# Score maxima over pairs of PSUM banks in a two-layer attention and expert kernel

### What does this kernel compute?

```python
xn = _layernorm(x)
x = x + _L0_attn_ref(xn, ...) + _L0_ffn_ref(xn, ...)   # rmsnorm on Q and K, gate; 16 experts of 64, top 2, and a shared expert
xn = _layernorm(x)
x = x + _L1_attn_ref(xn, ...) + _L1_ffn_ref(xn, ...)   # plain softmax attention; 8 experts of 352, top 2
# attention, per sequence and head:
energy = einsum('nhqd,nhkd->nhqk', q, k)               # 512 x 512
attn = softmax(energy / sqrt(8)); out = einsum('nhql,nhld->nhqd', attn, v)
```

### What was edited?

- M now fills two neighbouring, aligned banks (two matmuls of 512 columns, one semaphore), and one VectorE operation takes both maxima from them. The seven banks become one tensor; a bank pair is held by one stage, and at most two pairs are in work where three single banks were.
- For the first sequence the square (SQ) and the split into parts (PT) move from GpSimd to VectorE; its shared expert and BO come after its set-up; its set-up gets an earlier wanted moment. A ScalarE activation with the square root is put ahead of the first input.
- The scheduler plays with a distance of 0.4 us between the end of a task and its start on another engine, starts with the arrival of the inputs, and has changed durations and wanted moments for set-ups, routing and expert groups, so the orders of all engines change. A wait for AT's buffers and waits for both banks of a pair are added.

```diff
-SETUP = (-3.0, -0.4, 2.2, 3.4, 10.0, 10.6, 14.0, 17.5)
-ROUTE = (1.5, 4.6, 11.8, 18.2)
-GROUPS = ((3.2, 0.45), (6.8, 0.45), (13.6, 0.8), (20.0, 1.0))
+SETUP = (-10.02, -0.76, 2.81, 4.95, 9.87, 10.14, 14.3, 18.97)
+ROUTE = (0.88, 5.4, 11.8, 20.23)
+GROUPS = ((3.35, 0.47), (8.32, 0.46), (13.82, 1.1), (21.81, 1.0))
+SLACK = 0.4
...
-        put(4 * A + 0.3, "HAND", A)
+        put(4 * A + 0.6, "HAND", A)
         for g in range(G):
-            t = 4 * A + g
-            put(t - 1.75, "RF", A, g)
-            for u in range(HG * J):
-                put(t - 0.7 + u / 16, "M", A, g, u)
+            t = k = 4 * A + g
+            put(t - 1.75 if k else -7.5, "RF", A, g)
+            for u in range(HG * J // 2):
+                put(t - 0.7 + u / 8, "M", A, g, u)
...
-            put(t + 0.5, "BO", A)
-            put(t + 0.6, "SG", A)
-            put(t + 0.6, "SU", A)
-            put(t + 0.6, "GA", "SG", A)
-            put(t + 1.1, "SD", A)
+            later = t + 0.6 if A else -0.8
+            put(later - 0.1, "BO", A)
+            put(later, "SG", A)
+            put(later, "SU", A)
+            put(later, "GA", "SG", A)
+            put(later + 0.5, "SD", A)
...
+def parts_by(A):
+
+    return "POOL" if A else "DVE"
...
-AT_ONCE = {"M": 3, "E": 3}
+AT_ONCE = {"M": 2, "E": 3}
...
-            add(pool, ("SQ", A), 2.1, 2.2, (dve, ("QV", A, J - 1)), new and (pool, ("PT", A - 1, 1)))
-            add(dve, ("SS", A), 1.15, 1.25, (pool, ("SQ", A)), new and (dve, ("NM", A - 1)))
-            add(act, ("SS", A), 3.0, 3.1, (dve, ("SS", A)), new and (dve, ("NM", A - 1)))
-            add(dve, ("NM", A), 2.2, 2.3, (act, ("SS", A)))
+            square = pool if new else dve
+            add(square, ("SQ", A), 2.0, 2.1, (dve, ("QV", A, J - 1)), new and (parts_by(A - 1), ("PT", A - 1, 1)))
+            add(dve, ("SS", A), 1.4, 1.5, (square, ("SQ", A)), new and (dve, ("NM", A - 1)))
+            add(act, ("SS", A), 3.2 if new else 0.5, 3.3 if new else 0.6, (dve, ("SS", A)), new and (dve, ("NM", A - 1)))
+            add(dve, ("NM", A), 2.4, 2.5, (act, ("SS", A)))
...
-            add(pool, ("PT", A, a), 3.6, 3.7, (act, ("HI", A, a)), chain="PT")
-        add(sp, ("PW", A), 0.9, 4.0, (pool, ("PT", A, 0)), (pool, ("PT", A, 1)), chain="PW")
+            add(parts_by(A), ("PT", A, a), 3.7 if new else 2.1, 3.8 if new else 2.2, (act, ("HI", A, a)), chain="PT")
...
-            add(sp, ("RF", A, g), 3.4, 5.6, (sp, ("PW", A)), new and (pe, ("PV", A - 1, g, J - 1)), chain="RF")
-            for u in range(HG * J):
-                add(pe, ("M", A, g, u), 0.216, 0.45, u == 0 and (sp, ("RF", A, g)), chain="M")
-                add(dve, ("M", A, g, u), 0.62, 0.75, (pe, ("M", A, g, u)), chain="M")
-            add(pool, ("MP", A, g), 1.7, 1.75, (dve, ("M", A, g, HG * J - 1)), chain="MP")
+            add(sp, ("RF", A, g), 3.6, 6.0, (sp, ("PW", A)), new and (pe, ("PV", A - 1, g, J - 1)), chain="RF")
+            for u in range(HG * J // 2):
+                add(pe, ("M", A, g, u), 0.432, 0.66, u == 0 and (sp, ("RF", A, g)), chain="M")
+                add(dve, ("M", A, g, u), 1.15, 1.28, (pe, ("M", A, g, u)), chain="M")
+            add(pool, ("MP", A, g), 1.7, 1.75, (dve, ("M", A, g, HG * J // 2 - 1)), chain="MP")
...
-        add(dve, ("GA", *stage), 0.62, 0.75, (act, stage), (pe, stage), chain="gated")
+        add(dve, ("GA", *stage), 0.62, 0.75, (act, stage), (pe, stage), stage == ("SG", 0) and (dve, ("NM", 0)), chain="gated")
...
+    def places(kind):
+        width = WIDTH.get(kind, 1)
+        return [k for k in range(0, SLOTS - width + 1, width) if all(vacant[k:k + width])]
+
+    def choose(kind):
+
+        free = places(kind)
+        if WIDTH.get(kind, 1) == 1:
+            single = [k for k in free if k ^ 1 >= SLOTS or not vacant[k ^ 1]]
+            free = single or free
+        return free[0]
...
+                open_at[other] = max(open_at[other], task.end + (0.0 if other[0] == engine else SLACK))
...
+WIDTH = {"M": 2}
...
-        slot = [ctx.enter_context(nc.psum_tensor(f"slot{k}", [P, BANK], F32)) for k in range(SLOTS)]
+        banks = ctx.enter_context(nc.psum_tensor("banks", [P, SLOTS, BANK], F32))
+        slot = [banks[:, k, :] for k in range(SLOTS)]
...
-            if plan.nth[stage]:
-                eng.wait_ge(free[plan.ring[stage]], plan.nth[stage])
+            for old in sorted(plan.earlier[stage]):
+                eng.wait_ge(*emptied(old))
...
-                    h, j = g * HG + u // J, u % J
-                    nc.tensor.matmul(ps[:, 0:N], q_stack[0:STACK, h, j * P:(j + 1) * P], k_stack[0:STACK, h, :],
-                                     start=True, stop=True).then_inc(slot_full, 1)
+                    h = g * HG + u // 2
+                    for b in range(2):
+                        j = 2 * (u % 2) + b
+                        last = nc.tensor.matmul(slot[plan.ring[stage] + b], q_stack[0:STACK, h, j * P:(j + 1) * P],
+                                                k_stack[0:STACK, h, :], start=True, stop=True)
+                    last.then_inc(slot_full, 1)
...
+            sc.wait_ge(consts_set, 4)
+            nc.scalar.activation(warm[:], zeros[:, 0:1], ACT.Sqrt)
...
+                elif kind == "SQ":
+                    A = stage[1]
+                    for j in range(J):
+                        ve.wait_ge(*emptied(("QV", A, j)))
+                    nc.vector.tensor_tensor(squares[:].rearrange("p a t -> p (a t)"), qk_tok[:], qk_tok[:], ALU.mult)\
+                        .then_inc(sq_done, 1)
+                elif kind == "PT":
+                    A, a = stage[1:]
+                    ve.wait_ge(hi_done, 2 * A + a + 1)
+                    nc.vector.tensor_tensor(rest[:, a], qk[:, a], parts[:, a, 0], ALU.subtract)
+                    link(nc.vector.tensor_tensor(parts[:, a, 1], qk[:, a], parts[:, a, 0], ALU.subtract))
+                    nc.vector.tensor_tensor(parts[:, a, 2], rest[:, a], parts[:, a, 1], ALU.subtract)\
+                        .then_inc(parts_done, 1)
...
-                    nc.vector.tensor_reduce(mx[:, g, u // J, u % J:u % J + 1], ps[:, 0:N], AXIS.X, ALU.max)\
+                    k, j = plan.ring[stage], 2 * (u % 2)
+                    nc.vector.tensor_reduce(mx[:, g, u // 2, j:j + 2], banks[:, k:k + 2, :], AXIS.X, ALU.max)\
                         .then_inc(slot_free, 1)
...
+                    if A * G + g >= 1:
+                        ve.wait_ge(*emptied(("AT", (A * G + g - 1) // G, (g - 1) % G)))
```

More of the change, by code:

```diff
@@ L219, in tasks @@
     pe, act, dve, pool, sp = "PE", "ACT", "DVE", "POOL", "SP"
+    for A in range(B):
+        at["x", A] = 0.0
+        add("IN", ("x", A), 1.5, 7.2 if A == 0 else 3.0, chain="x")
     for A in range(2 * B):
@@ L224, in tasks @@
         x_ready = [(dve, ("OY", A - B)), (dve, ("YC", s // 2, s % 2))] if l else []
-        add(dve, ("LN", A), 1.75, 1.8, *x_ready, new and (dve, ("XN", A - 1)))
+        ahead = {1: (dve, ("SS", 0)), 2: (dve, ("PT", 0, 1))}.get(A)
+        add(dve, ("LN", A), 1.5, 1.6, ("IN", ("x", A)) if l == 0 else None, ahead, *x_ready, new and (dve, ("XN", A - 1)))
         add(pool, ("LN", A), 1.05, 1.1, (dve, ("LN", A)))
@@ L257, in tasks @@
         for a in range(2):
-            add(act, ("QK", A, a), 0.5, 0.66, (pe, ("QK", A, a)), new and (pool, ("PT", A - 1, a)), chain="QK")
+            add(act, ("QK", A, a), 0.5, 0.66, (pe, ("QK", A, a)), new and (parts_by(A - 1), ("PT", A - 1, a)), chain="QK")
             add(act, ("HI", A, a), 0.53, 0.68, (act, ("QK", A, a)), new and (sp, ("PW", A - 1)), chain="HI")
-            add(pool, ("PT", A, a), 3.6, 3.7, (act, ("HI", A, a)), chain="PT")
-        add(sp, ("PW", A), 0.9, 4.0, (pool, ("PT", A, 0)), (pool, ("PT", A, 1)), chain="PW")
+            add(parts_by(A), ("PT", A, a), 3.7 if new else 2.1, 3.8 if new else 2.2, (act, ("HI", A, a)), chain="PT")
+        add(sp, ("PW", A), 0.9, 4.0, (parts_by(A), ("PT", A, 0)), (parts_by(A), ("PT", A, 1)), chain="PW")
         values = [(dve, ("QV", A, J - 1))] if l == 0 else [(dve, ("VG", A, half)) for half in range(2)]
@@ L281, in tasks @@
                     used = (pe, ("PV", old // (G * J), old // J % G, old % J)) if old >= 0 else None
-                    add(act, ("E", A, g, j, a), 0.51, 0.66, (pe, ("E", A, g, j, a)), used, chain="E")
+                    add(act, ("E", A, g, j, a), 0.49, 0.66, (pe, ("E", A, g, j, a)), used, chain="E")
                 add(pe, ("PV", A, g, j), 1.07, 1.3, *[(act, ("E", A, g, j, a)) for a in range(HG)], (dve, ("HAND", A)),
@@ L365, in engine_orders @@
     found, gated = tasks()
-    waiting = {key: set(task.needs) for key, task in found.items()}
     after = {key: [] for key in found}
+    missing = {}
     for key, task in found.items():
-        for need in waiting[key]:
+        needs = set(task.needs)
+        missing[key] = len(needs)
+        for need in needs:
             after[need].append(key)
-    ready = {engine: [] for engine in ("PE", "ACT", "DVE", "POOL", "SP")}
```

(75 more changed lines are left out.)

### What does the profiler show before the change?

One profiled execution on the slowest core, in us unless ns is written; L12 is line 12 of the kernel. 1 busy time (PEld: TensorE's weight loads), 2 busy tenths in 40 slices (PEclk: granted clock), 3 DMA queues, 4 the chain that ended last, 5 costly groups with the idle time before them and its releaser, 6 DMA issues.

```text
span 697.6 us, 12382 instructions
## 1 busy us (share of the span) xinstructions
PE 611.0 (88%) x3812; PEld 317.1 (45%) x3812; DVE 515.6 (74%) x1120; ACT 436.2 (63%) x809; POOL 313.0 (45%) x413
## 2 busy tenths in 40 slices
PE   2745698999999698899999998999999999999970
PEld 1422133644444443343455573564563654644620
DVE  5978969878779978687877688757677776486512
ACT  1332368778777467567756665667676676576680
POOL 4655861974155615554482156630275221212253
PEclk9866589999999899999999999999999999999996
DMA  8923515554355333345555426464456453343011
GB/s 244 294 85 107 169 51 172 168 164 147 113 134 141 92 120 123 101 135 167 161 152 180 130 84 214 126 185 142 135 164 173 138 171 105 109 143 117 5 58 45
DMA packets 83395, 95.25 MB, mean 137 GB/s; under 512 B 7555, under 2 KB 70531, under 8 KB 83331
## 3 DMA queue, kind: packets, MB, share of 16 engines
q1 hardware_dynamic: 79234, 86.08, 41.0%
q0 software_dynamic: 4096, 8.40, 4.2%
HBM read 67.84 MB, written 26.21 MB: 135 GB/s over the span
## 4 chain that ended last, share of the span: by engine, by line
PE 67%; DVE 12%; DMA 7%; SPq 5%; issue 4%; POOL 3%; ACT 2%; POOLq 0%; DVEq 0%; ACTq 0%
PE pv_ps L858 14%; PE slot L829 13%; PE slot L846 13%; PE slot L806 9%; PE slot L819 6%; DMA wbuf<-in_experts 4%; DVE mx L1207 2%; POOL yg L1284 2%; PE slot L795 2%; DVE x L1106 2%; SPq L671 2%; PE slot L788 2%; PE slot L731 2%; PE slot L866 1%; DMA q_stack<-mxT 1%
## 5 line engine op out<-in xcount | busy, mean ns | idle before, releaser
L1207 DVE TENSOR_REDUCE mx<-slot 128x1 f32<-128x512 f32 x512 | 330.6, 684 | 117.8 <-PE slot L829 116.0
L976 ACT ACTIVATE probsT<-slot 128x512 f32<-128x512 f32 x512 | 278.8, 598 | 63.4 <-PE slot L846 62.3
L829 PE MATMUL slot<-k_stack,q_stack 72*128 72x512 bf16 x512 | 198.2, 395 | 9.7 <-DMA k_stack<-parts_hbm 4.2
L846 PE MATMUL slot<-q_stack,k_stack 75*128 75x512 bf16 x512 | 191.3, 388 | 6.8 <-DMA q_stack<-mxT 3.7
L858 PE MATMUL pv_ps<-probsT,v 128*32 128x512 f32 x1024 | 139.1, 615 | 4.7 <-ACT probsT L976 4.4
L1296 POOL TENSOR_TENSOR hid<-th,up 128x512 f32<-128x512 f32 (+2 forms) x56 | 71.2, 1273 | 102.3 <-DVE th L1070 88.0
L829 PEld LDWEIGHTS slot<-k_stack,q_stack 72*128 72x128 bf16 x512 | 50.5, 99 | 116.7 <-issue 76.3
L1284 POOL DMA_INDIRECT yg<-ys_hbm,index x64 | 61.7, 965 | 52.8 <-issue 26.7
L1273 POOL DMA_INDIRECT xs_hbm<-xn,index x64 | 63.7, 995 | 42.1 <-DVE index L1197 26.3
L806 PEld LDWEIGHTS slot<-xgT,wbuf 128*128 128x128 f32 (+1 forms) x576 | 72.5, 182 | 20.6 <-issue 13.2
L806 PE MATMUL slot<-xgT,wbuf 128*128 128x128 f32 (+1 forms) x576 | 76.9, 276 | 3.1 <-DMA wbuf<-in_experts 3.1
(11 more groups left out here) (124 smaller groups left out, 578.3 us busy)
## 6 DMA issues: line engine op xcount, KB each, us to landing
wbuf<-in_experts SPq DMA_DIRECT2D x48, 544.0 KB, 4.5
q_stack<-parts_hbm SPq DMA_DIRECT2D x96, 96.0 KB
k_stack<-parts_hbm SPq DMA_DIRECT2D x96, 96.0 KB
wbuf<-in_experts SPq DMA_DIRECT2D x64, 128.0 KB, 2.9
xg<-xs_hbm SPq DMA_DIRECT2D x28, 256.0 KB, 3.8
ys_hbm<-ys SPq DMA_DIRECT2D x28, 256.0 KB, 3.8
parts_hbm<-parts SPq DMA_DIRECT2D x16, 384.0 KB, 3.2
xs_hbm<-zeros SPq DMA_DIRECT2D x2, 2048.0 KB, 13.2
```

The costliest lines, as they stand in the source:

```text
L829: nc.tensor.matmul(ps[:, 0:N], q_stack[0:STACK, h, j * P:(j + 1) * P], k_stack[0:STACK, h, :], start=True, stop=True).then_inc(slot_full, 1)
L846: nc.tensor.matmul(ps[:, 0:N], k_stack[0:STACK + MAXROWS, h, j * P:(j + 1) * P], q_stack[:, h, :], start=True, stop=True).then_inc(slot_fu ...
L976: nc.scalar.activation(probsT[:, k % PROBS, a, :], ps[:, 0:N], ACT.Exp, scale=SCALE).then_inc(slot_free, 1)
L1207: nc.vector.tensor_reduce(mx[:, g, u // J, u % J:u % J + 1], ps[:, 0:N], AXIS.X, ALU.max)\
```

### How fast was the old version?

| | before |
|---|---|
| median of three runs | 704.26 us (698.97 to 706.76) |
| the profiled execution's own time | 700.62 us |
| its span | 697.6 us |
| TensorE matmul busy | 611.0 us, 88% of the span |
| VectorE busy | 515.6 us, 74% |
| ScalarE busy | 436.2 us, 63% |
| GpSimd busy | 313.0 us, 45% |
| mean granted TensorE clock | 0.948 of full speed |
| chain of waits that ended last | PE 67%, DVE 12%, DMA 7%, SPq 5% |

### Faster or slower?

Run time went up by 2.0%.

The changed kernel takes 717.65 us (median of 10 runs, 713.89 to 725.62) against 703.66 us for the kernel before beside it (698.97 to 708.12): ratio 1.0204, 95% interval 1.0163 to 1.0244. It is slower by about 2%, outside the predicted 674 to 706 us. Ratios are taken over fast runs alone, so they can differ from the quotient of the medians in the last digit. The profiled execution took 719.79 us, with a span of 717.9 us.

The account below looks back on a forecast made before the run. TensorE was taken to bound the long middle, and waits for routing and set-up on VectorE the start. Gains of 11 us (earlier start), 2 (joined maxima) and 2 (clock) made 15 us: 704 to 689 us, range 674 to 706 us.

Parts of the forecast that it names:

- In the long middle TensorE bounds: From 523 to 628 us TensorE is busy for 102.72 of 105 us, VectorE 74.72, so VectorE savings there hardly count.
- The first maxima start some 16 us earlier: At the start: 5.2 us routing wait gone, 3 us shorter first set-up, 8 us other work out of the way.
- I keep 11 us: At the start: of some 16 us lead, 11 us last, as postponed routing and set-ups still load VectorE up to 105 us.
- The routing is wanted later, so the 5.2 us wait goes: At the start: first maxima no longer wait for routing on VectorE from 55.46 to 60.64 us, saving 5.2 us.
- Joining saves 41 us of VectorE, of which 2 us count: Over 256 pairs: each joined maximum saves 0.16 us, 41 us of VectorE, 2 us credited to the time.
- Steadier matmuls give 2 us of clock back: At the start, where the clock is 0.71: steadier matmuls should give 2 us back.
- The way to the other side: Pairs holding four of seven banks cost 1.2 us at 25 of 32 groups, 30 us: 719 us; slower by over 1%: 0.13.

### Why was the prediction wrong?

The forecast was a gain of 15 us to 689 us; measured was 717.65 us against 703.66 us before, ratio 1.0204.

**The main cause.** What costs is the new order of work, not the joined operation. Of the 20.3 us by which the profiled span grew, 12.3 are the same matmuls taking longer at a lower clock (TensorE busy 623.3 us against 611.0), 8.7 are TensorE's idle time in the middle, 0.2 the start, and the end gave 0.9 back. The three longest waits of the middle (4.6, 5.7 and 4.0 us; before the change there was one, of 5.15 us) come with 30.7 us at half clock: in each the queue stood behind maxima or their split, and these behind a routing block, a block adding the experts' results, or the gathers of those results on GpSimd. With three stages of maxima and one split of maxima moved ahead of those blocks, and nothing else changed, the kernel took 711.04 us (ratio 1.012).

**Why the pairs bring such an order out as a loss.** With single banks and all else of the change kept, the kernel took 698.98 us (ratio to before 0.9926); the pairs turn that into 717.65 us. Making the first scores a stage of two banks redraws the order of the whole program. Every one of these kernels ends at the earliest 37 us after the last expert product, and only left-over attention can fill that stretch. Single banks left 33.4 us of TensorE's work there, the pairs 19.9, which is 10.4 of the 20.4 us between these two spans; 6.7 more are busy time. With single banks and only the last expert groups put later, so that 17.4 us were left, the ratio was 1.0142: 15 of the 19 us came back as a loss without any pair, a part of it through the clock. Pairs with the old wanted moments left 0.4 us and took 733.99 us, with 16.8 us more idle time at the end than the kernel before and 18.1 us more busy time; the change with the scheduler's distance at 0 left none and took 726.07 us, though it split the last group's maxima 18 us earlier than the kernel before.

**Against the kernel before** the end isn't the cause, as that kernel left 17.3 us there, less than the changed one. At this amount of work left, 10 of the 14 us lie in the rest of the new order (ratio 1.0142 with single banks and 17.4 us left) and 4 in the pairs; the two ratios' intervals overlap (1.0084 to 1.02 and 1.0163 to 1.0244), so the 4 us are no more than likely. Those 10 us are TensorE's clock for the most part: its busy time was 620.9 us there and 611.0 us before. In the changed kernel 37.5 us of the middle were at half clock against 13.7, and 6.8 of the 37.5 weren't traced to single waits. Moving these four stages forward won 6 of the 14 us, so the three waits aren't all of it.

The Trainium skill (TensorE: Matmul & The Clock Gate, HAM oscillation) counts the loss as half of the throttled time: 24 us more in the middle make 12 us by it, an estimate. The trace agrees roughly: busy time grew by 9.9 us in the middle (530.2 to 540.1) and by 12.3 us in all.

Step by step:

- "In the long middle TensorE bounds": right, and it was the step to go on from. No term of the sum asked how the new order would treat that bound; idle time there, put at nothing, grew by 8.7 us.
- "The first maxima start some 16 us earlier": they came 11.2 us earlier (49.42 for 60.64 us), with the first scores 8.3 us earlier (47.15 for 55.46 us).
- **"I keep 11 us": the step that failed first.** Nothing was kept. I had the postponed routing and set-ups cost 5 us; the routing went in among the first group's maxima for 6 us, TensorE stood 6.6 us for it, and the group's maxima were complete 3.2 us earlier (72.40 for 75.59 us). GpSimd, still splitting q and k of the second sequence, began to split them into bf16 parts at 75.91 us instead of 75.80. TensorE's idle time up to 105 us is 41.7 us against 41.5.
- "The routing is wanted later, so the 5.2 us wait goes": its wanted moment had moved from 1.5 to 0.88, earlier, which the diff shows. The first maximum now came 2.3 us behind the first scores, but the wait for the routing returned behind the second pair, as the 6.6 us. Before the change, too, the last 2.2 us of the 5.2 were not routing but the second sequence's norm (58.46 to 60.64 us).
- "Joining saves 41 us of VectorE, of which 2 us count": both sizes were off. The maxima's busy time fell by 23.2 us and VectorE's whole busy time by 12.6 us. The sum took 0.16 us a pair from the durations of operations seen singly, but single maxima behind one another overlap: three in 1.87 us, a row that stood there before the forecast and makes two of them 1.25 us, against 1.22 us for a pair. But what was saved counted for more: with the maxima of each pair taken by two operations in the same order the kernel took 725.64 us, 8 us more.
- **"Steadier matmuls give 2 us of clock back": the step that turned the sign.** TensorE's busy time grew by 12.3 us. Up to 105 us the granted clock was 0.74 against 0.77, and in the middle the half clock rose from 13.7 to 37.5 us.
- The way to the other side was named with 719 us, close in time by luck, for another reason: pairs holding four of seven banks. The scores' waits for the maxima rose from 3.9 us before to 20.6 us, but they were 20.5 us with single banks too, where the kernel took 698.98 us.
- A term was missing altogether: the overlap of attention with the last gathering. The kernel before showed it, with TensorE busy for 17.3 of the last 36.7 us. Against that kernel it came out near nothing (0.9 us), but it decides between the variants of the change.

What stays open: why the scheduler lets attention run ahead with pairs, what brings the half clock with single banks and the last expert groups later (37.5 us in the middle, with one wait of more than 3 us), and whether pairs with other moments would beat 699 us. It wasn't tried. The distance and the moved first set-up weren't timed apart with single banks.

### What carries over to other kernels?

When a diff changes a scheduler's durations, widths or priorities, the local saving can be the small term, as it was here; find out which chain is serial at the end and how much of the bottleneck engine's work the new order leaves beside it. That number follows from the instruction order alone, and between like kernels it went with the time here: with single banks 33.4 and 17.4 us left gave 699 and 713 us, with pairs 19.9 and 0.4 us left gave 718 and 734 us. It isn't enough by itself: the kernel before left 17.3 us and took 704 us, so look at the waits in the middle and the granted clock as well. An earlier start is worth nothing until the first stage that consumes a whole group is earlier too, on every engine that it passes.

### What did the runs show of the hardware?

- One maximum over 1024 columns of two neighbouring banks took 1220 ns, one over 512 took 684 ns: 148 ns less for two. The Trainium skill (VectorE: DVE Perf Modes, The TRN2 errata) gives 120 cycles plus one per element from PSUM at 0.96 GHz, which as an estimate is 125 ns saved and 1192 ns for the pair; the trace's numbers lie a little above. But behind one another the operations overlap, and four joined ones took 4.77 us (1.19 each) where three single ones took 1.87 us (0.62 each), so in a row a pair saves some 0.05 us. With the order kept, joining all 256 pairs took 14.0 us off VectorE's busy time (517.0 to 503.0), the same 0.05 us a pair.

```profile
77.72 4.77 DVE L1264 TENSOR_REDUCE mx<-banks 128x2 f32<-128x1024 f32 x4
```

- The matmul clock halved around waits of 4 to 6 us. TensorE stood from 167.5 to 172.1 us; the granted clock was 0.50 from 171.7 to 185.4 us, and the matmul durations say the same: two of 512 columns took 1.03 us at 172.09 us and 0.61 us at full clock (189.11 us). With four stages moved forward the waits were 3.60, 3.34 and 2.25 us, and the time at half clock beside them 10.3, 3.4 and 10.2 us, in place of 13.7, 6.8 and 10.2 us: at the third it stayed, though the wait had fallen from 4.04 to 2.25 us.
